# Gated layer: 128 instead of 64 columns of edges looked up on TensorE, and the other 128 gathered at the experts' pace

### What is the reference?

```python
h = (x_flat @ W_gat).reshape(M, HEADS, NUM_EXPERTS)          # 16 numbers per node
a_src = (h * att_src).sum(-1)
a_dst = (h * att_dst).sum(-1)
e = leaky_relu(a_src[src] + a_dst[dst], negative_slope=0.2)  # one row per edge
e_max = segment_max(e, dst); ee = exp(e - e_max[dst])
denom = segment_sum(ee, dst)
alpha = ee / (denom[dst] + 1e-16)
agg = segment_sum(h[src] * alpha[:, :, None], dst) + b_gat
scores = layernorm(agg, ln_gamma, ln_beta).reshape(M, HEADS, NUM_EXPERTS).mean(1)
topk_s, topk_i = top_k(scores, 2); w = softmax(topk_s)
for ei in range(NUM_EXPERTS):
    g = where(topk_i == ei, w, 0.0).sum(-1)
    hh = gelu(x @ W1[ei] + b1[ei])
    out = out + g[..., None] * (hh @ W2[ei] + b2[ei])
```

### What was edited?

`NLU` goes from 64 to 128, so two columns (`LUT`) are looked up after each tile, and 128 gathers are left. A gather no longer waits for its group of 16 to come free: of each 11 (`PACE`), four wait for one activation each of a step of the experts, and five for one output tile each; two have no wait. VectorE multiplies the looked-up columns by the attention vector in two halves, since the scratch tile holds no more, and the loads of the low parts go twice as fast through the steps.

```diff
-        NLU = 64
+        NLU = 128
+        LUT, PACE = 2, 11
         NG2 = NJ2 - NLU
...
                         for b in range(NG2 // GB):
-                            if b >= GS:
-                                pool.wait_ge(got[b % GS], 16 * GB * (b // GS))
                             for j in range(b * GB, (b + 1) * GB):
+                                n, i = 1 + j // PACE, j % PACE
+                                if 1 <= i <= FC0:
+                                    pool.wait_ge(acted, (n + 1) * FC0 + i)
+                                elif FC0 < i <= FC0 + GT:
+                                    pool.wait_ge(rows_read, n * GT + i - FC0)
                                 pool.indirect_dma_start(out=ST[:, j, :], out_offset=None, in_=h_tab,
...
-                        scaled = picked[:, :, :, :].rearrange("p n t f -> p (n t f)")[:, 0:NLU * F].rearrange("p (j f) -> p j f", f=F)
-                        c.inc(v.tensor_tensor(scaled, ST[:, NG2:NJ2, A0:W], att[:, 0, :].unsqueeze(1).broadcast_to([P, NLU, F]), ALU.mult))
-                        c.wait()
-                        c.seq(v.tensor_reduce(ST[:, NG2:NJ2, 0:H], scaled.rearrange("p j (h c) -> p j h c", h=H), AX, ALU.add))
+                        HL = NLU // 2
+                        scaled = picked[:, :, :, :].rearrange("p n t f -> p (n t f)")[:, 0:HL * F].rearrange("p (j f) -> p j f", f=F)
+                        for half in range(2):
+                            js = slice(NG2 + half * HL, NG2 + (half + 1) * HL)
+                            c.inc(v.tensor_tensor(scaled, ST[:, js, A0:W], att[:, 0, :].unsqueeze(1).broadcast_to([P, HL, F]), ALU.mult))
+                            c.wait()
+                            c.seq(v.tensor_reduce(ST[:, js, 0:H], scaled.rearrange("p j (h c) -> p j h c", h=H), AX, ALU.add))
...
                                 ins.then_inc(rows_out, 1)
-                                look_up()
+                                for _ in range(LUT):
+                                    look_up()
...
-                            while k < min(NLU // LBN, LSL + (n + 1) * GT // LBN):
+                            while k < min(NLU // LBN, LSL + (n + 1) * GT * LUT // LBN):
                                 lows(k)
```

### Where does the old version spend its time?

The page is one execution under the profiler, slowest core; times in us unless marked ns, Lnnn a source line. Parts: engine busy times, 40 slices in busy tenths (PEclk is TensorE's granted clock), DMA queues, the critical chain, the costliest instruction groups (busy, mean ns, idle before and its releaser), DMA issues. The chain is left out here.

```text
span 2974.1 us, 48722 instructions
## 1 busy us (share of the span) xinstructions
PE 2248.3 (76%) x10758; PEld 1706.2 (57%) x10759; DVE 1871.9 (63%) x4562; ACT 852.7 (29%) x2019; POOL 1515.8 (51%) x1278
## 2 busy tenths in 40 slices
PE   3577787777776378999986778888888875559990
PEld 2455565565554266777763455555555553449990
DVE  5556677777767543333628568888788875464446
ACT  0121222222221142222322154555554531103332
POOL 0387888888887103777220066566565630005550
PEclk7676777778777678999986889999999997559995
DMA  6666777777777702222217365555555541712225
GB/s 246 146 96 104 118 126 123 117 113 132 118 120 100 199 10 59 66 54 64 81 39 235 104 184 165 160 167 165 164 166 159 164 99 50 270 43 69 71 69 180
DMA packets 252952, 365.50 MB, mean 123 GB/s; under 512 B 35230, under 2 KB 185157, under 8 KB 252613
## 3 DMA queue, kind: packets, MB, share of 16 engines
q0 software_dynamic: 109808, 194.70, 32.6%
q1 hardware_dynamic: 123157, 139.37, 15.6%
q10 hardware_dynamic: 19904, 30.41, 2.9%
HBM read 248.56 MB, written 115.82 MB: 123 GB/s over the span
## 5 line engine op out<-in xcount | busy, mean ns | idle before, releaser
L1148 POOL DMA_INDIRECT sum_tab<-Vs,spot x416 | 704.4, 1693 | 183.9 <-issue 97.9
L2532 POOL DMA_INDIRECT KV<-kv_tab,iS x448 | 438.5, 979 | 244.6 <-issue 122.7
L1054 PE MATMUL psV<-XN,Bs 128*128 x832 | 317.3, 492 | 162.5 <-issue 138.8
L1054 PEld LDWEIGHTS psV<-XN,Bs 128*128 128x128 f32 x832 | 157.5, 229 | 294.1 <-issue 287.9
L2712 PE MATMUL psQ<-Qs,hotT 128*128 x904 | 244.3, 417 | 19.2 <-issue 10.6
L1123 ACT COPY Vs<-psV 128x512 f32<-128x512 f32 x208 | 121.9, 586 | 473.2 <-DMA sum_tab<-Vs,spot 393.8
L2723 PE MATMUL psO<-msg,hot 128*128 128x264 f32 x896 | 236.0, 409 | 13.6 <-issue 8.6
L2712 PEld LDWEIGHTS psQ<-Qs,hotT 128*128 128x128 f32 x904 | 168.3, 202 | 80.0 <-issue 55.4
L1535 POOL DMA_INDIRECT ST<-h_tab,src x192 | 183.9, 958 | 58.5 <-issue 58.5
L2723 PEld LDWEIGHTS psO<-msg,hot 128*128 128x128 f32 x896 | 167.8, 197 | 58.7 <-issue 26.3
L2269 POOL DMA_INDIRECT xb<-xn_tab,token_of x64 | 62.4, 975 | 254.2 <-POOLq L148 229.9
(11 more groups left out here) (588 smaller groups left out, 4250.8 us busy)
## 6 DMA issues: line engine op xcount, KB each, us to landing
kb<-key_rows SPq DMA_DIRECT2D x104, 256.0 KB, 4.0
sum_tab<-zeros ACTq DMA_DIRECT2D x52, 256.0 KB, 3.0
parts<-sum_tab SPq DMA_DIRECT2D x20, 640.0 KB
ye_tab<-Ye SPq DMA_DIRECT2D x20, 640.0 KB, 3.5
Y<-ye_tab SPq DMA_DIRECT2D x20, 640.0 KB
lowB<-sort_tab SPq DMA_DIRECT2D x23, 384.0 KB, 6.8
keyB<-sort_tab SPq DMA_DIRECT2D x22, 384.0 KB, 6.2
W1r<-in_L_ffn_w_dram ACTq DMA_DIRECT2D x4, 2048.0 KB, 16.4
```

The costliest lines, as they stand in the source:

```text
L1054: ins = nc.tensor.matmul(psV[:, r % 2, x, :], Bs[:, q % 2, 2 * h + x, :], XN[:, bass.ds(t, 1), :].rearrange("p a d -> p (a d)"), start=Tru ...
L1148: pool.indirect_dma_start(out=sum_tabs[k], out_offset=bass.IndirectOffsetOnAxis(ap=spot[:, s, u:u + 1], axis=0), in_=Vs[:, j % VR, :], in_ ...
L2532: pool.indirect_dma_start(out=KV[:, s, u, :], out_offset=None, in_=kv_tab, in_offset=bass.IndirectOffsetOnAxis(ap=iS[:, s, u:u + 1], axis= ...
```

### How long did it take before?

| | |
|---|---|
| median of 3 runs | 2973.59 us (2964.41 to 2976.71) |
| profiled execution, its own time | 2975.95 us |
| span of the profiled execution | 2974.1 us |
| busy share of the span | PE 76%, PEld 57%, DVE 63%, ACT 29%, POOL 51% |
| first and last gather of the source rows (POOL) | 1189.2 and 1430.3 us |
| first and last product of `down` (PE) | 1164.8 and 1547.8 us |

### Did it help?

Slower: a run takes 1.6% more time than it did.

| | before | after |
|---|---|---|
| median | 2970.96 us (8 runs, 2962.45 to 2976.71) | 3017.37 us (8 runs, 3006.04 to 3021.82) |
| ratio to before | | 1.0158, 95% interval 1.0138 to 1.0177 |
| profiled execution, its own time / span | 2975.95 / 2974.1 us | 3010.15 / 3008.4 us |
| first to last product of `down` (starts) | 1164.8 to 1547.8, 383.0 us | 1162.8 to 1588.4, 425.6 us |
| last gather of the source rows | 1430.3 us | 1456.2 us |

The interval means 41 to 53 us more, of which the gated layer's experts take 425.6 - 383.0 = 42.6 us. The two profiled spans differ by only 34.3 us: the program before the first `down` was 2.0 us shorter in the second one, and the part behind the last `down` 6.3 us shorter (1420.0 against 1426.3 us). The change touches neither part, and the runs of one kernel differ by more than that.

What follows compares the result with a forecast made beforehand. The prediction took TensorE to bound the gated layer, busy for all 50.00 us of a window. It added 64 x 0.68 = 43.5 us to 2973.6 us, giving 3017.1 us, range 3006 to 3028.

Steps and rivals of the forecast that it cites:

- TensorE bounds the layer and a column costs it 0.68 us, nothing hidden: Gated layer: TensorE, always busy, pays 0.68 us per looked-up column; 64 added columns make 43.5 us.
- The removed gathers shorten nothing that counts: Gated layer's end: VectorE waited 3.61 us for the last gather, but ScalarE's exponential releases the gate's last part; no gain.
- The spaced gathers finish before the last columns: Gated layer: waits between the remaining gathers space them over steps 1 to 12, ending before the last looked-up columns.
- VectorE is nearly filled by two columns per tile: Gated layer: VectorE needs 2.78 us per tile plus one-hots, against TensorE's 3.08; stalls allowed up to about 10 us.
- The other side: Gated layer's end: gathers-to-gate chain orders it, columns fill TensorE's idle time, 2970 us; faster 0.03, within 0.5% 0.04.

### Why was the prediction right?

The main cause: TensorE bounds the gated layer, and the change gives it 64 more columns of edges to look up (two behind each output tile of the experts instead of one), 0.67 us each, in a stream that has hardly a gap (busy for 381.3 of 383.4 us before). With the products of these look-ups alone added to the kernel before, by doing each look-up product twice, the program took 3014.0 us (1.25 to 1.8% more than before), and the experts' products spread over 425.3 us. The whole change took 3017.4 us (1.38 to 1.77% more) and 425.6 us, against 383.0 us before.

Point by point, as it was forecast:

- *TensorE bounds the layer and a column costs it 0.68 us, nothing hidden; 64 columns make 43.5 us.* Right. Measured were 0.67 us by the spacing of the copies (3.07 us with two columns per tile, 1.73 with none), and 42.6 us by the length of the layer. The forecast of 3017 us stood on this term alone. That the time came out 0.3 us from the sum is luck, though: the sum started from 2973.6 us, the median of three runs, and over eight runs the kernel before took 2970.96 us, while the change cost 46.4 us (41 to 53) and not 43.5; the two offsets, 2.6 and 2.9 us, cancel. At the granted clock of 1.00, the 2.4 GHz level, 42.6 / 64 = 0.666 us are about 1600 cycles for a look-up, whose product is 400 float32 numbers wide: four cycles for each of the 400. The Trainium skill, "FP8 and Floating Point Precision", section "TensorE Precision Notes", says that true float32 takes four passes through the array; this trace agrees, with its four cycles.
- *The removed gathers shorten nothing that counts, since the wait for them was 3.61 us and not the end's.* Right. With 64 gathers left out of the kernel before, it took 2971.0 us beside 2971.6, an interval of -0.13 to +0.20%, though the last gather started 82 us earlier. There VectorE no longer waited for the gather, but longer for ScalarE: 3.7 us instead of 0.6 for the exponential behind the copies of step 13, and 27.3 us instead of 25.7 for the one behind step 18, which starts the gate's last part (27.9 us in the changed kernel).
- *The spaced gathers finish before the last columns.* Right: the last one started at 1456.2 us, the last column's mask at 1463.6. With the waits between the gathers taken out again, the changed kernel took 3012.8 us (1.16 to 1.68% more than before), and its experts' products 425.4 us.
- *VectorE is nearly filled by two columns per tile and may stall TensorE, up to about 10 us.* Waits were seen but cost nothing. Loads of the one-hots into TensorE waited 8.2 us in all for VectorE's masks. But the products recorded no wait for VectorE (their 1.5 us of idle time in the layer went to one activation of ScalarE), and the tiles came every 3.07 us both in the changed kernel and where the products were doubled without more work for VectorE. The forecast also made VectorE fuller than it was: it added up the recorded lengths of a mask and a sum, 2.78 us for two columns, but they overlap, and two columns take 2 x 1.22 = 2.44 us; with the one-hots, VectorE's work for two tiles takes some 5.86 us of TensorE's 6.14. The range needed no room on that side.
- *The other side: the chain from gathers to gate orders the end, and the columns fall into idle time, 2970 us.* It fell at both halves: TensorE had 2.1 us of idle time in the whole layer to take in 43 us of products, and earlier gathers moved nothing.

What stays open: the medians of the changed kernel and of those with the products alone or without the pacing differ by 3 to 5 us, within their intervals. Whether a part of that is real wasn't settled; the layer itself is equally long in all three to 0.3 us. Open too is the part behind the experts: from the last product of `down` to the end it took 1420.0 to 1420.9 us in the three kernels with 128 gathers (the changed one, the one without the waits, the one with fewer gathers alone) and 1426.3 and 1426.7 us in the two with 192. That is one profiled execution of each, and the medians don't bear out a gain of 6 us: fewer gathers alone made the program at most 0.13%, or 4 us, faster by its interval.

### What carries over to other kernels?

Before work is moved to another engine, look at which of the two has idle time in that stage: here it went from one that paused between its operations to one that was busy for all of its 50 us, and the price was what one such operation adds to the spacing of the finished tiles, times their count: 43.5 us forecast and 42.6 us in the layer. The recorded durations would have given too much: each look-up is recorded as two products of 0.50 us, yet it costs 0.67 us, as their recorded times overlap. For the same reason the recorded lengths, added up, made VectorE look fuller than it was; the starts, taken from one operation to the next, gave the right time. What such a move frees is worth only what the end still waits for; a wait of a few microseconds behind the freed work, with another wait of 25 us after it, said here that it is nothing. And the waits of weight loads in the profile were no lost time here, since the spacing of the finished tiles didn't grow.

### What did the runs show of the hardware?

That TensorE's loads can wait 8.2 us in total for VectorE, with single waits up to 0.6 us, and the products lose nothing, hadn't been expected: a tile with such a wait of 0.33 us and the next one without took 3.07 us each. A likely reason, by the recorded times alone, is that the load of one 128x128 float32 tile takes 0.19 us and a product of 400 columns 0.50 us, so a late load has room behind the products before it. Neither 64 gathers more or fewer on GpSimd (0.95 us each, about 1.26 us from one to the next) nor their timing changed the length of the experts' products by more than 0.9 us.
